# Layer 1's expert slots from a page table built inside the convolution's steps, with rows scattered from SBUF

**Profiler page.** How to read it: one execution, slowest core, us unless ns; L and a number is a source line. 1 busy time by engine, 2 the same in 40 slices (tenths; PEclk the granted TensorE clock), 3 DMA queues, 4 the chain that set the end, 5 groups by cost and what they waited for, 6 DMA issues and landing times. The chain is left out here.

```text
span 1505.5 us, 34425 instructions
## 1 busy us (share of the span) xinstructions
PE 1222.3 (81%) x9718; PEld 900.2 (60%) x9719; DVE 990.3 (66%) x2849; ACT 649.0 (43%) x1495; POOL 729.1 (48%) x947
## 2 busy tenths in 40 slices
PE   1698888888888889699899967988886268999871
PEld 1466666666666666366566635766665167888640
DVE  3577677777777776666366635688865595677533
ACT  0366666666666667111244412434452103555310
POOL 4466566666666664001255447654321005555476
PEclk9999999999999999799999968899998557999996
DMA  8544444344443441500133311011000002235315
GB/s 200 124 110 109 113 106 104 104 102 110 114 111 104 103 114 45 218 39 11 26 78 82 73 40 29 20 44 37 16 15 15 29 0 53 73 81 75 60 52 154
DMA packets 114050, 116.39 MB, mean 77 GB/s; under 512 B 18352, under 2 KB 101824, under 8 KB 108960
## 3 DMA queue, kind: packets, MB, share of 16 engines
q1 hardware_dynamic: 104448, 95.66, 23.9%
q0 software_dynamic: 9536, 19.90, 7.0%
HBM read 72.89 MB, written 41.05 MB: 76 GB/s over the span
## 5 line engine op out<-in xcount | busy, mean ns | idle before, releaser
L569 DVE TENSOR_REDUCE neg_max<-s 128x2 f32<-128x512 f32 (+1 forms) x384 | 254.2, 683 | 111.2 <-PE s L294 110.9
L438 ACT ACTIVATE probs<-st 128x512 f32<-128x512 f32 x384 | 222.0, 596 | 141.0 <-PE st L315 131.0
L598 POOL TENSOR_SCALAR_AFFINE_SELECT probs<-probs 128x512 f32<-128x512 f32 x256 | 160.1, 636 | 181.8 <-ACT probs L438 181.5
L1055 POOL DMA_INDIRECT e_xs<-table,e_at x170 | 161.2, 948 | 133.3 <-DVE e_h L1167 60.8
L1113 PE MATMUL e_gb<-e_gu,e_xsT 128*128 x522 | 180.4, 457 | 0.1
L315 PE MATMUL st<-Qs,Ks 73*128 73x256 bf16 (+1 forms) x1024 | 150.1, 249 | 32.6 <-DMA Qs<-shift_rows 31.4
L294 PE MATMUL s<-Ks,Qs 128*128 128x128 bf16 (+1 forms) x1536 | 154.7, 224 | 21.9 <-DMA Qs<-q_parts 20.8
L294 PEld LDWEIGHTS s<-Ks,Qs 128*128 128x128 bf16 (+1 forms) x1536 | 112.1, 100 | 55.7 <-DMA Qs<-q_parts 20.5
L1150 ACT ACTIVATE e_gate<-e_gb,e_xs 128x128 f32<-128x128 f32 (+1 forms) x261 | 94.3, 397 | 113.0 <-PE e_gb L1113 112.9
L1161 DVE COPY e_hT<-e_hb 128x256 f32<-128x256 f32 x170 | 72.2, 425 | 82.4 <-PE e_hb L1122 82.2
L770 PE MATMUL e_r<-xT,e_shared_gu 128*128 (+1 forms) x192 | 95.3, 635 | 22.6 <-DVE e_hidden L937 22.6
(11 more groups left out here) (211 smaller groups left out, 2507.1 us busy)
## 6 DMA issues: line engine op xcount, KB each, us to landing
Ks<-k_parts SPq DMA_DIRECT2D x96, 192.0 KB
Qs<-q_parts SPq DMA_DIRECT2D x64, 192.0 KB
e_sorted_y<-e_ys SPq DMA_DIRECT2D x41, 256.0 KB, 2.2
Qs<-q_parts SPq DMA_DIRECT2D x32, 200.0 KB
k_parts<-parts SPq DMA_DIRECT2D x32, 192.0 KB, 2.1
q_parts<-parts SPq DMA_DIRECT2D x32, 192.0 KB, 2.4
table<-xn SPq DMA_DIRECT2D x32, 132.0 KB, 2.1
table<-xn SPq DMA_DIRECT2D x8, 528.0 KB, 4.0
```

The source lines that it names most:

```text
L438: nc.scalar.activation(probs[g][:, part * 512:(part + 1) * 512], st_bank[i % ST_BANKS][:, :], ACT.Exp, scale=scale).then_inc(exp_done, 1)
L569: nc.vector.tensor_reduce(neg_max[:, p, t, h0:h0 + nh], s_bank[i % S_BANKS][:, 0:nh * (t + 1) * P].rearrange("p (h k) -> p h k", h=nh), AX ...
L598: nc.gpsimd.affine_select(out=tile, in_=tile, compare_op=ALU.is_ge, fill=0.0, base=0, pattern=[[0, GH], [1, P]], channel_multiplier=-1).th ...
L1055: nc.gpsimd.indirect_dma_start(out=xs[u][:, :], out_offset=None, in_=m.table, in_offset=bass.IndirectOffsetOnAxis(ap=at[c][:, u:u + 1], ax ...
```

**Timings so far.**

| what | value |
|---|---|
| time, median of 3 runs | 1503.35 us (1502.75 to 1503.53) |
| span of the profiled execution | 1505.5 us |
| PE (matmul) busy | 1222.3 us, 81% |
| VectorE (DVE) busy | 990.3 us, 66% |
| GpSimd (POOL) busy | 729.1 us, 48% |
| ScalarE (ACT) busy | 649.0 us, 43% |
| DMA traffic | 116.39 MB, mean 77 GB/s |

**Reference program.**

```python
x = x + attention(layernorm(x))                 # 16 heads of 8, causal
x = x + moe0(layernorm(x))                      # 16 experts, top 1, hidden 256, and a shared expert
x = x + long_convolution(layernorm(x))          # the phase called convolution below
x = x + moe1(layernorm(x))                      # 8 experts, top 2, hidden 128, and a shared expert

def long_convolution(x):
    x_proj = x @ in_w + in_b
    mod = gelu(x @ mod_w1 + mod_b1) @ mod_w2 + mod_b2            # hidden 512
    x_fft = rfft((x_proj * mod).transpose(0, 2, 1), n=256)
    y = irfft(x_fft * rfft(kernel, n=256)[None], n=256).transpose(0, 2, 1)
    return y @ out_w + out_b

def moe1(x):
    scores = softmax(x @ gate_w.T)
    top_scores, sel = top_k(scores, 2)
    out = (silu(x @ w1s) * (x @ w3s)) @ w2s                       # shared
    for each token and each of its two experts e:                 # routed
        xe = x * score
        out += (silu(xe @ w1[e]) * (xe @ w3[e])) @ w2[e]
    return out
```

**Modification.** Layer 1's slots are handed out step by step. After a group's pairs are known, nine bf16 matmuls rank its tokens within their classes and count them; in the next step (part W, one behind Z) VectorE adds the running counts, opens new pages of 128 slots for classes whose page is full, writes the group's slots and records each page's class. GpSimd then scatters the group's 8 tiles of normalized rows from SBUF to the slots in DRAM. The DRAM pages are filled with zeros beforehand. The experts phase loads four pages with one ordinary DMA. The convolution's steps are all unrolled (a loop ran two of them before), and the normalized rows have two buffers.

```diff
+    if m.paged:
+        m.xs_groups = [env.sb(ctx, m.name + f"xs{i}", [P, YT, ROW], F32) for i in range(XRING // YT)]
+        m.xs = [m.xs_groups[i // YT][:, i % YT, :] for i in range(XRING)]
+        return
...
-                pe.wait_ge(gathered[r % XRING], 16 * i + 16 * (before[r % XRING] + r // XRING + 1))
+                if not m.paged:
+                    pe.wait_ge(gathered[r % XRING], 16 * i + 16 * (r // XRING + 1))
+                elif r % YT == 0:
+                    pe.wait_ge(gathered[r // YT % 2], 16 * i + 16 * (r // XRING + 1))
...
+        def load(t, tiles, u):
+            if t >= XRING:
+                env.wait_alone(sp, h_done, picks * (t - XRING + YT))
+            sp.dma_start(m.xs_groups[u][:, 0:tiles, :],
+                         m.sorted_x[t * P:(t + tiles) * P, :].rearrange("(t p) d -> p t d", p=P)
+                         ).then_inc(gathered[u], 16)
+        env.rows_stored(sp)
+        for n, t in enumerate(range(0, NJ, YT)):
+            load(t, min(YT, NJ - t), n % 2)
+            if n >= XRING // YT + 1:
+                store(t - XRING - YT, (n + 1) % 2, YT)
+        first = NJ + -NJ % YT - XRING - YT
+        for n, t in enumerate(range(first, NJ, YT)):
+            store(t, (first // YT + n) % 2, min(YT, NJ - t))
...
-    LOOP0 = 3
-
     def steps(eng, body):
-        for c in range(-A, LOOP0):
-            body(0, c)
-        with eng.Fori(0, NSTEP - A - LOOP0) as i:
-            body(i, LOOP0)
-        for c in range(NSTEP - A, NSTEP - Z):
+        for c in range(-A, NSTEP - W):
...
+            if on(i, c, Z):
+                dst, done = fill(i, c, "rank", 0)
+                pe.wait_ge(choice, CHOICES * (q + Z) + CHOICES)
+                rows = pairs[:, :, :].rearrange("p t e -> p (t e)")
+                nc.tensor.matmul(dst[:, 0:GT * CL], w.before[:, :], rows[:, :], start=True, stop=False,
+                                 skip_group_check=True)
+                for back in range(1, GT + 1):
+                    last = nc.tensor.matmul(dst[:, back * CL:(GT + 1) * CL], w.ones_bf[:, :],
+                                            rows[:, 0:(GT + 1 - back) * CL], start=False, stop=(back == GT),
+                                            skip_group_check=True)
+                last.then_inc(done, 1)
...
-                need(act, table_out, 16 * (q + Z))
+                need(act, rows_out[(q + Z) % 2], 16 * GT * ((q + Z) // 2))
...
+        COUNT, END, OFF, PAGE, ONE, NEW, UPTO, FROM, DIFF, OFF_NOW, END_NOW, STEP, T1, T2 = range(14)
+        row = lambda k: paging[:, k, :]
+        each = lambda k: paging[:, k, :].unsqueeze(1).broadcast_to([P, GT, CL])
...
+        def ranks_of(i, c):
+            src, done = full(dve, i, c - 1, "rank", 0)
+            link_slot(nc.vector.tensor_tensor(row(OFF_NOW), row(COUNT), row(OFF), ALU.add))
+            nc.vector.tensor_tensor(ranks[:, :, :], src[:, 0:GT * CL].rearrange("p (t e) -> p t e", t=GT),
+                                    each(OFF_NOW), ALU.add)
+            nc.vector.tensor_tensor(row(COUNT), src[:, GT * CL:(GT + 1) * CL], row(COUNT), ALU.add
+                                    ).then_inc(done, 1)
+            copied(dve, i, c - 1, "rank", 0)
+        def slots_of(i, c):
+            q = i + c + W
+            link_slot(nc.vector.scalar_tensor_tensor(out=taken[:, :], in0=row(COUNT), scalar=float(P - 1),
+                                                     in1=row(END), op0=ALU.add, op1=ALU.subtract))
+            link_slot(nc.vector.tensor_scalar(taken[:, :], taken[:, :], 7, None, ALU.logical_shift_right))
+            link_slot(nc.vector.tensor_scalar(row(NEW), taken[:, :], float(P), None, ALU.mult))
+            link_slot(nc.vector.tensor_tensor_scan(row(T1), row(ONE), row(NEW), 0.0, ALU.mult, ALU.add))
+            link_slot(nc.vector.tensor_scalar(row(UPTO), row(T1), paging[:, PAGE, 0:1], None, ALU.add))
+            link_slot(nc.vector.tensor_tensor(row(FROM), row(UPTO), row(NEW), ALU.subtract))
+            nc.vector.tensor_tensor(row(END_NOW), row(END), row(OFF), ALU.add)
+            link_slot(nc.vector.tensor_tensor(row(T1), row(FROM), row(END), ALU.subtract))
+            link_slot(nc.vector.tensor_tensor(row(DIFF), row(T1), row(OFF), ALU.subtract))
+            link_slot(nc.vector.tensor_tensor(over[:, :, :], ranks[:, :, :], each(END_NOW), ALU.is_ge))
+            link_slot(nc.vector.tensor_tensor(over[:, :, :], over[:, :, :], each(DIFF), ALU.mult))
+            link_slot(nc.vector.tensor_tensor(ranks[:, :, :], ranks[:, :, :], over[:, :, :], ALU.add))
+            link_slot(nc.vector.tensor_tensor(ranks[:, :, :], ranks[:, :, :], pairs[:, :, :], ALU.mult))
+            link_slot(nc.vector.tensor_reduce(slot[:, :], ranks[:, :, :], AX.X, ALU.add))
+            nc.vector.tensor_copy(m1.slot_i[:, q * GT:(q + 1) * GT], slot[:, :]).then_inc(slots_ready, 1)
+            nc.vector.tensor_scalar(row(T1), row(UPTO), w.lane_slot[:, 0:1], None, ALU.is_le)
+            link_slot(nc.vector.scalar_tensor_tensor(out=row(T2), in0=row(NEW), scalar=0.0, in1=row(DIFF),
+                                                     op0=ALU.is_gt, op1=ALU.mult))
+            nc.vector.tensor_tensor(row(END), row(END), row(NEW), ALU.add)
+            link_slot(nc.vector.tensor_tensor(row(OFF), row(OFF), row(T2), ALU.add))
+            nc.vector.tensor_copy(row(PAGE), paging[:, UPTO, CL - 1:CL].broadcast_to([P, CL]))
+            link_slot(nc.vector.scalar_tensor_tensor(out=row(T2), in0=row(FROM), scalar=w.lane_slot[:, 0:1],
+                                                     in1=row(T1), op0=ALU.is_le, op1=ALU.subtract))
+            link_slot(nc.vector.tensor_tensor(m1.page_class[:, :], m1.page_class[:, :], row(T2), ALU.add))
...
+            if on(i, c, W):
+                ranks_of(i, c)
+            if on(i, c, Z):
                 statistics(q, Z, 1)
...
+            if on(i, c, W):
+                slots_of(i, c)
             if on(i, c, Y):
...
+            if on(i, c, W):
+                if q + W == 0:
+                    pool.wait_ge(m1.pages_cleared, 16)
+                pool.wait_ge(slots_ready, q + W + 1)
+                for t in range(GT):
+                    at_slot = (q + W) * GT + t
+                    nc.gpsimd.indirect_dma_start(out=m1.sorted_x, out_offset=bass.IndirectOffsetOnAxis(
+                        ap=m1.slot_i[:, at_slot:at_slot + 1], axis=0), in_=xn4[(q + W) % 2][:, t, :],
+                        in_offset=None).then_inc(rows_out[(q + W) % 2], 16)
             if on(i, c, A):
...
-    def sync_program(sp):
-        def step(i, c):
-            q = i + c
-            if on(i, c, Z):
-                env.wait_alone(sp, choice, CHOICES * (q + Z) + CHOICES)
-                sp.dma_start(env.table1[bass.ds((q + Z) * GTOK, GTOK), :].rearrange("(t p) d -> p t d", p=P),
-                             xn4[:, :, :]).then_inc(table_out, 16)
...
+    def rows_stored(eng):
+        for n in range(2):
+            eng.wait_ge(rows_out[n], 16 * GT * (NSTEP // 2))
+    env.rows_stored = rows_stored
...
+    def tensor_program(pe):
+        pe.wait_ge(step, STEPS)
+        for pick in range(m.picks):
+            last = nc.tensor.matmul(down_bank[0:1, pick * P:(pick + 1) * P], tile_down[:, pick:pick + 1],
+                                    env.w.ident[:, :], start=(pick == 0), stop=(pick == m.picks - 1),
+                                    skip_group_check=True)
+        last.then_inc(filled, 1)
...
+    def vector_program(dve):
+        env.paged(dve)
...
-        env.table1 = nc.dram_tensor("table1", [NT * P, ROW], F32).ap()
+        m1.sorted_x = nc.dram_tensor("e1_sorted_x", [m1.NJ * P, ROW], F32).ap()
...
-        env.xn4 = sb(held, "xn4", [P, GT, ROW], F32)
+        env.xn4 = [sb(held, f"xn4_{n}", [P, GT, ROW], F32) for n in range(2)]
...
-                route1 = route_and_shared_phase(nc, scope, env, m1, chosen_pairs(env, m1, pairs), shared=False)
+                pages1 = page_experts_phase(nc, scope, env, m1)
...
+            sp.dma_start(m1.sorted_x.rearrange("(t p) d -> p t d", p=P),
+                         w.zeros[:, :].unsqueeze(1).broadcast_to([P, m1.NJ, ROW])).then_inc(m1.pages_cleared, 16)
             experts0[0](sp)
```

More of the change, by code:

```diff
@@ L985, in experts_phase @@
     w = m.w
-    xs, at = m.xs, m.at
-    YT = 4
+    xs = m.xs
     HRING = 4
@@ L998, in experts_phase @@
     at_ready = sem(ctx, m.name + "at_ready")
-    gathered = env.rows_gathered
-    before = list(env.rows_before)
-    env.rows_before = [n + (NJ - u + XRING - 1) // XRING for u, n in enumerate(before)]
+    gathered = [sem(ctx, m.name + f"rows_in{u}") for u in range(XRING // YT if m.paged else XRING)]
     x_filled = sem(ctx, m.name + "x_filled")
@@ L1040, in gpsimd_program @@
     def gpsimd_program(pool):
+        at = m.at
         pool.wait_ge(m.sorted, 1)
@@ L1047, in indices @@
                 if not isinstance(n, int) or n > 0:
-                    env.wait_alone(pool, gathered[u], 16 * (n + before[u]))
```

(146 more changed lines are left out.)

5 lines of the change are left out of this document (3 added, 2 removed).

**Effect.** The kernel needs nearly the same time, 0.5% more.

The changed kernel takes 1511.72 us (median of 8 runs, 1508.96 to 1516.85) against 1503.26 us of the kernel before (8 runs). The ratio is 1.005, 95% interval 1.0034 to 1.0067: it is slower, by about 8.5 us. The profiled executions span 1512.8 and 1505.5 us, 7.3 us apart.

What follows compares the result with a forecast made beforehand. The prediction took the path to run through the joint and the convolution's steps, with experts bound by TensorE: 38 - 33 - 9 + 3, about -1 us of gain, so 1503 us, range 1480 to 1522 us.

Steps and rivals of the forecast that it cites:

- The joint gives about 38 us: Between convolution and layer 1's experts: 60.2 us of the old path go and 22.5 us come, a gain of about 38 us.
- VectorE's page work ahead of the spectrum product costs 33 us in the steps: Convolution steps: page work almost whole on the path, 6.2 us in four steps, about 3.5 in two, 1 in one.
- GpSimd's scatters ahead of its gathers: Two steps still holding gathers: the next inverse deviation comes some 4.7 us late, costing 9 us in two steps.
- Unrolling gives 3 us: Convolution steps: unrolling the two looped steps may give back 3 us.
- The experts stay bound by TensorE: Experts phase: TensorE still bounds it, with one wide load for four gathers; no gain or loss in the sum.
- The strongest way to the other side: Steps: VectorE's page work fits its waits in half of them and GpSimd is never late; kernel ends near 1478 us.

**Why the prediction was wrong.**

The main cause of the slowdown is the page arithmetic that VectorE now does in the convolution's steps, ahead of the spectrum product. These steps grew by 40.2 us in the profiled executions and gave back all of the 37.8 us that the joint between convolution and experts had won; with the page arithmetic left out they were 31.3 us shorter, and the kernel took 1478.15 us in place of 1511.72. Nearly half of that price is one of place and not of amount. Ahead of the spectrum product the work delays the output matmuls and, behind them on TensorE, the logits, for which VectorE then waits. Moved behind the spectrum product, with nothing removed, it made the steps 15.4 us shorter and the kernel took 1499.96 us, no slower than the kernel before (ratio 0.9984, 0.9963 to 1.0006). The rest is amount: in the steps that still hold gathers from layer 0 VectorE has no idle time left, and with the work moved and all scatters left out besides they take 36 us, where they took 31 to 33. Another 3.2 us came at the end of the program, by GpSimd's longer closing drain.

The prediction said 1503 us, no change that counts, with a range of 1480 to 1522 us. The time lies in the range, but the kernel is slower by 8.5 us, and the sum of about 1 us of loss was too small. Two costs had no term in it, and that is where it failed: the longer closing drain of GpSimd at the end of the program (3.2 us), and TensorE's lower clock in one late step (3.9 us). Term by term:

- The joint gives about 38 us. It gave 37.8 (85.1 us before, 47.3 after): 20.9 us from the last pairs to the first transpose, where 22.5 were added up. The eight scatters with the last one's landing took 11.1 us, where the sum had 13.4; the load of four pages took 2.9, where it had 2.4. The sum counts six wide page operations; there are five, a slip of about 0.2 us.
- VectorE's page work ahead of the spectrum product costs 33 us in the steps. The mechanism was right, and the kernels with the work moved and left out show it. In the four early steps with all the work the prediction had 6.2 us each and 9 us for GpSimd's lateness, less 3 us for the unrolling, 31 us in all, and they grew by 30. Some of that closeness is luck, since the lateness in it was priced too high. In the next two steps it had 3.5 us each, and they grew by 7.7 and 4.2: there the term was 4.9 us too small. In the first of the two TensorE was granted 0.78 of full speed against 0.94 before, and 64 matmuls whose end ends the step took 21.6 us in place of 17.7. With the page work moved the clock was 0.89, the matmuls took 17.7 us and the step 32.4 us in place of 38.0. The price repeats in a second execution (21.5 us, with the first 24 scatters left out). That TensorE's added idle time (7.7 us of the step against 4.2) is what lowered the clock is an inference: no run changed one without the other.
- GpSimd's scatters ahead of its gathers make the inverse deviation late by 4.7 us in each of two steps. It was 3.3 us (9.5 us after the first addition, where 6.1 is the rule), so this term was 2.8 us too large in all; without these scatters the two steps took 37.3 and 37.4 us in place of 41.0. Unlike the late steps, these two gained nothing when the page work was moved (41.5 us each), as it stands ahead of GpSimd's work in either place.
- Unrolling gives 3 us. Put alone into the kernel before, it gave 2.4 us in the profiled steps and a ratio of 0.9978 (0.9958 to 0.9997).
- The experts stay bound by TensorE. They did: 163.5 us from the first gate-and-up matmul to the combination's first gather before, 163.6 after, with 23 wide loads in place of 91 gathers.
- The end of the program has no term in the sum, and 3.2 of the 7.3 us between the two profiled executions arise there. GpSimd's closing drain, an instruction at the very end of its program, ended 5.9 us after its last DMA in the kernel before, hidden behind the output's last store, and 9.2 us after it in the changed kernel, 3.3 us behind the store's landing. With all scatters left out it was 5.3 us again.
- The strongest way to the other side was that VectorE's page work would fit into its waits in half of the steps. As the kernel stands it does not. But the waits are there, 5.9 to 7.2 us ahead of the choice in each of the last three steps (5.6 to 7.9 us in the kernel before), only behind the work and not in front of it: with the work moved behind the spectrum product the steps with gathers stayed full, and the last three took 32.6, 32.4 and 24.9 us, within 2.1 us of the kernel before.

The 1.5 us by which the first addition comes later lies ahead of the change's steps. Its time varied between executions (948.4 to 955.0 us in the seven profiled ones), so these 1.5 us can't be put down to the change. The zero fill of the pages, 6.0 MB that landed in 34.5 us, cost nothing that the trace shows: layer 0's first expert transpose starts at 735.2 us after and 735.4 before. In the profiled pair 7.3 us are located by stretch; the medians differ by 8.5, and where the remaining 1.2 us arise is open.

**What to carry to other kernels.**

When work goes into an engine's idle time, ask on which side of the work that idle time lies: an engine that waits for the answer to something it produced itself has room behind that product and none ahead of it. Where the engine has no idle time, only the amount counts, and the place gives nothing back. Price added DMAs of an engine that serves several consumers in order by who stands behind them, and follow the program to its very last instruction, since closing drains of the engines are hidden only as long as something else ends later. Where a change leaves TensorE idle for longer, read the granted clock of that stretch too: here one step paid 3.9 us at the lower level.

**What the hardware showed.**

GpSimd's closing drain ended 5.3 us after its last DMA with no scatters to DRAM in the program, 8.6 us with 40 and 9.2 us with 64, although the last scatter lay some 250 us back. These three programs share 207 gathers; the kernel before, with 298 gathers and no scatter, had 5.9 us.

VectorE's small page operations are mostly fixed cost. Those over 28 elements a partition took 0.17 to 0.24 us, and those over 224 elements 0.39. By the two groups below, of step 6, 196 more elements cost 203 ns; an estimate from that is 1 ns an element and some 160 ns that the operation costs whatever its size.

```profile
L1638 DVE TENSOR_TENSOR c_over<-c_ranks,c_paging 128x224 f32<-128x224 f32 x1 | 0.4, 391 | 0.0
...
L1635 DVE TENSOR_TENSOR c_paging<-c_paging 128x28 f32<-128x28 f32 x1 | 0.2, 188 | 0.0
```

The Trainium skill, in VectorE: DVE Perf Modes, section "The TRN2 errata — SBUF-src ops pay a fixed extra latency per instruction", says that such operations pay a fixed sum for each instruction, so that many small ones pay it many times. The trace agrees: eight times the elements cost twice the time.

An eight-element VectorE operation (c_shift) took 2.31 us in the steps in which GpSimd's addition of the bias, 2.35 us long, runs beside it, and 0.18 us in a step without one. Chain of waits of the kernel before:

```profile
1120.15 2.31 DVE c_shift L1594
...
1150.41 0.18 DVE c_shift L1594
```

The Trainium skill, in SBUF — State Buffer, section "SBUF: two separate sides", says that VectorE and GpSimd share a pair of ports as an exclusive lock, held for a whole instruction by whichever starts first; for an operation of VectorE with two SBUF inputs, as this one, that holds against a GpSimd operation that reads SBUF. The trace agrees: the small operation starts 0.06 us behind GpSimd's large one and ends with it. These 2.3 us lie on the chain of both kernels.

A one-input operation met the same: with the page work behind the spectrum product, its second operation (128x28, c_taken) took 1.21 us in each of the six steps in which GpSimd's addition for the spectrum, 1.27 us long, ran beside it, and 0.18 us elsewhere.
